# A graph layer's first product with the normalised input, from fp16 high and low parts in place of fp32

### What is the reference?

```python
xn = _layernorm(x)                                   # x: 3125 x 256
# two graph convolutions: h = relu(A (xn W1) + b1), then A (h W2) + b2
# a linear-attention mixer, with no softmax:
kv = einsum('bhsd,bhse->bhde', layernorm(xn wk.T), layernorm(xn wv.T)) / S
mix = einsum('bhsd,bhde->bhse', xn wq.T, kv) @ wo.T + bo
x = x + gcn(xn) + mix
# slice attention on layernorm(x): softmax slice weights over 8 heads x 64, tokens, output product
x = x + ffn(_layernorm(x))
```

### What was edited?

In the first stage each `xnT` tile is also written as fp16: ScalarE writes the high part (`turned_high`), VectorE the low part, the tile less its high part (`turned_low`), and the spill sends these two in place of the fp32 tile, with the same number of bytes. At the start of the slices stage `M` is scaled by a number found from its largest entry (a reduce on VectorE, a transpose and a one-column product on TensorE in the middle of the first sums, a reciprocal), `W2` by the same, and `M` is split into fp16 high and low parts. `gcn_out` then makes three fp16 matmuls for each of the two chunks in place of one fp32 matmul. The product with `W2` stays in fp32. The residual takes the scale out again. The parts lie in places of tiles that are spent by then.

```diff
@@ -112,7 +112,7 @@
             return nc.dram_tensor(name, shape, dt, kind="Internal").ap()
 
 
-        s.xnT_d = dram("xnT_spill", (NB * 128, KC * BL))
+        s.xnT_d = dram("xnT_spill", (NB * 128, 2 * KC * BL), F16)
         s.table_d = dram("table_spill", (N, HID))
         s.dinv_d = dram("dinv_spill", (N,))
 
@@ -122,19 +122,25 @@
         s.h1 = s.h1_flat[:, :].rearrange("p (b c) -> p b c", b=NB)
         s.h2 = sb("h2_parts", [BL, NB, 2 * HID], F16)
 
-        s.aggT_all = sb("agg_rows", [128, WP * BL])
+        s.aggT_all = sb("agg_rows", [128, N + 128])
         s.aggT = s.aggT_all[:, 0:N]
         s.dinvN = sb("dinv_cols", [BL, NB])
-        s.keyT = sb("keyT", [128, NB, WP], F16)
-        s.loT = sb("loT", [128, NB, WP], F16)
+        s.spent = sb("places", [128, 2 * NB * WP], F16)
+        s.keyT, s.loT = (s.spent[:, a * NB * WP:(a + 1) * NB * WP].rearrange("p (t w) -> p t w", w=WP) for a in range(2))
         s.flag = sb("covered", [128, 1], I32)
         s.ident = sb("ident", [128, 128])
         s.ones = sb("ones", [128, 128])
         s.half = sb("minus_half", [128, 1])
         s.plus = sb("plus_half", [128, 1])
         s.ident16 = sb("ident16", [128, 128], F16)
-        s.iotaW = sb("iotaW", [128, BL, 2], F16)
-        s.sb1 = sb("scaled_b1", [BL, HID])
+        s.iota_all = sb("iotaW", [128, 256], F16)
+        s.iotaW = s.iota_all[:, 0:2 * BL].rearrange("p (c n) -> p c n", n=2)
+        s.sb1_all = sb("scaled_b1", [128, HID])
+        s.sb1 = s.sb1_all[0:BL, :]
+
+        s.M16 = [[s.iota_all[:, :], s.sb1_all[:, :].bitcast(F16)],
+                 [s.aggT_all[:, N:N + 128].bitcast(F16), s.spent[:, 4 * KC * BL:4 * KC * BL + D]]]
+        s.M_small = sb("M_scale", [128, 4])
         s.inv_s = sb("inv_scale", [128, 1])
         s.M = sb("M", [128, KC, D])
         s.bsum = sb("b2_bo", [BL, D])
@@ -276,6 +282,7 @@
     xin = take(s, BL, [XU, D])
     xn = take(s, BL, [4, D])
     xnT = take(s, 128, [U, KC * BL])
+    xnT16 = take(s, 128, [U, 2 * KC * BL], F16)
     st = take(s, BL, [3, 6])
     mv = take(s, BL, [4, 2])
     shift = take(s, BL, [4])
@@ -374,6 +381,7 @@
     deg_mm, deg_sb, deg_sum, flag_mm, flag_r, dinv_r, W1_r = (
         sem(x) for x in ("degmm", "degsb", "degsum", "flag", "flagr", "dinv", "W1s"))
     clipped, made, logits, biases = sem("clip"), sem("made"), sem("logits"), sem("biases")
+    xh_r, xl_r = sem("xh"), sem("xl")
     top_r, top_mm, scale_r, wc_hi, wc_lo = sem("top"), sem("topmm"), sem("scale"), sem("wchi"), sem("wclo")
     s.prepared = sem("prepared")
     s.hot = semaphore(nc, s, "bc_hot")
@@ -382,7 +390,7 @@
     ROW, TOP, DEG = 128, 256, 400
     CHECKED = NB + 5
     FIRST_HOTS = (20, 21, 23, 24)
-    s.hots = s.aggT_all[:, :].bitcast(F16).rearrange("p (k g c w) -> p k g c w", k=2, g=WP // 2, w=2)
+    s.hots = s.aggT_all[:, 0:WP * BL].bitcast(F16).rearrange("p (k g c w) -> p k g c w", k=2, g=WP // 2, w=2)
     SPLIT_AT = 18
     LAST = NB + 7
 
@@ -421,8 +429,8 @@
             sp.dma_start(xin[:, i % XU, :], t["x"][i * BL:(i + 1) * BL, :]).then_inc(loaded[i % XU], 16)
 
         def spill(i):
-            sp.wait_ge(xnT_r, i + 1)
-            sp.dma_start(s.xnT_d[i * 128:(i + 1) * 128, :], xnT[:, i % U, :]).then_inc(spilled[i % U], 16)
+            sp.wait_ge(xl_r, i + 1)
+            sp.dma_start(s.xnT_d[i * 128:(i + 1) * 128, :], xnT16[:, i % U, :]).then_inc(spilled[i % U], 16)
 
         def load_weight(*names):
             for name in names:
@@ -583,6 +591,11 @@
             dve.scalar_tensor_tensor(s.h1[:, i, HID:2 * HID], hraw[:, i, :], s.dinvN[:, i:i + 1], s.h1[:, i, 0:HID],
                                      ALU.mult, ALU.subtract).then_inc(lo_r, 1)
 
+        def turned_low(i):
+            dve.wait_ge(xh_r, i + 1)
+            dve.tensor_tensor(xnT16[:, i % U, KC * BL:], xnT[:, i % U, :], xnT16[:, i % U, 0:KC * BL],
+                              ALU.subtract).then_inc(xl_r, 1)
+
         def first_hots(g):
 
 
@@ -644,6 +657,8 @@
                 normalise(k - 6)
             for i in halves(k - 1):
                 split_low(i)
+            if 4 <= k < NB + 4:
+                turned_low(k - 4)
             if k == 5:
                 dve.wait_ge(sc_row, 1)
                 for j in range(KC):
@@ -743,8 +758,14 @@
             act.wait_ge(tp_r, i + 1)
             if i >= U:
                 act.wait_ge(hmm_r, i - U + 1)
+                act.wait_ge(xl_r, i - U + 1)
+            act.activation(xnT[:, i % U, :], bank(s, TP, 128, 0, KC * BL), ACT.Copy).then_inc(xnT_r, 1)
+
+        def turned_high(i):
+            act.wait_ge(xnT_r, i + 1)
+            if i >= U:
                 act.wait_ge(spilled[i % U], 16 * (i // U))
-            act.activation(xnT[:, i % U, :], bank(s, TP, 128, 0, KC * BL), ACT.Copy).then_inc(xnT_r, 1)
+            act.activation(xnT16[:, i % U, 0:KC * BL], xnT[:, i % U, :], ACT.Copy).then_inc(xh_r, 1)
 
         def squares(i):
             act.wait_ge(kvmm_r, i + 1)
@@ -791,6 +812,8 @@
                 features(i)
             if 1 <= k <= NB:
                 normal(k - 1)
+            if 3 <= k < NB + 3:
+                turned_high(k - 3)
             if k == SPLIT_AT:
                 act.wait_ge(dinv_r, 2)
             for i in halves(k):
@@ -1368,9 +1391,9 @@
     adj = s.adj[0:BL, 0:NB * N].rearrange("p (j h d) -> p j h d", j=NB, d=BL)
     spare = s.h1_flat[:, :].bitcast(F32)
     base = FREE + CHUNK * D
-    xnT = [s.keyT[:, :, :].rearrange("p t w -> p (t w)").bitcast(F32)[:, 0:KC * BL],
-           s.loT[:, :, :].rearrange("p t w -> p (t w)").bitcast(F32)[:, 0:KC * BL],
-           piece(s, base, 128, [KC * BL])]
+    xnT = [s.spent[:, 0:2 * KC * BL], s.spent[:, 2 * KC * BL:4 * KC * BL],
+           piece(s, base, 128, [2 * KC * BL], F16)]
+    top, top1, inv_M, scale_M = (s.M_small[:, a:a + 1] for a in range(4))
     yT = [piece(s, base + (1 + a) * KC * BL, 128, [2 * KC * BL], F16) for a in range(2)]
     sw16 = [piece(s, base + 3 * KC * BL + a * INNER, BL, [2 * INNER], F16) for a in range(2)]
     assert base + 3 * KC * BL + 2 * INNER <= REGION
@@ -1386,9 +1409,11 @@
 
     CV, G2, TP, LG, UTB, SWT = [0, 1], 2, 3, 4, 5, 7
     names = ("conv", "scaled", "rowsin", "w2", "x2", "st", "mv", "ve", "rstd", "y", "tp", "yT", "lgmm", "lg", "mx",
-             "sub", "ex", "sm", "rc", "sw", "swt", "swT", "ut", "acc", "xb", "yh", "yl", "swh", "swl", "zeroed")
+             "sub", "ex", "sm", "rc", "sw", "swt", "swT", "ut", "acc", "xb", "yh", "yl", "swh", "swl", "zeroed",
+             "top", "topmm", "scale", "Mhi", "Mlo")
     (conv, scaled, rows_in, w2_r, x2_r, st_r, mv_r, ve_r, rstd_r, y_r, tp_r, yT_r, lgmm_r, lg_r, mx_r,
-     sub_r, ex_r, sm_r, rc_r, sw_r, swt_r, swT_r, ut_r, acc_r, xb_r, yh_r, yl_r, swh_r, swl_r, zeroed) = (sem(x) for x in names)
+     sub_r, ex_r, sm_r, rc_r, sw_r, swt_r, swT_r, ut_r, acc_r, xb_r, yh_r, yl_r, swh_r, swl_r, zeroed,
+     top_r, top_mm, scale_r, M_hi, M_lo) = (sem(x) for x in names)
     s.ut_done, s.total_done, s.lg_done, s.yT_done, s.swT_done = acc_r, ut_r, lg_r, yT_r, swT_r
     loaded = [sem(f"inx{u}") for u in range(8)]
     loaded_t = [sem(f"int{u}") for u in range(3)]
@@ -1466,6 +1491,9 @@
             if i == NB - 3:
                 mixing.take_products(act)
 
+        act.wait_ge(scale_r, 2)
+        for k in range(KC):
+            act.activation(s.M16[0][k], s.M[:, k, :], ACT.Copy, scale=scale_M).then_inc(M_hi, 1)
         slots(4, (3, weights_high), (1, y_high), (1, turned), (2, exponent), (4, weights_turned), (4, token_weights))
 
     def vector(dve):
@@ -1485,7 +1513,8 @@
         def residual(i):
             dve.wait_ge(w2_r, i + 1)
             dve.wait_ge(xb_r, i + 1)
-            dve.tensor_tensor(x2_at(s, i), bank(s, G2, BL, 0, D), x2_at(s, i), ALU.add).then_inc(x2_r, 1)
+            dve.scalar_tensor_tensor(x2_at(s, i), bank(s, G2, BL, 0, D), inv_M[0:BL, :], x2_at(s, i), ALU.mult,
+                                     ALU.add).then_inc(x2_r, 1)
 
         def statistics(i):
             dve.wait_ge(x2_r, i + 1)
@@ -1533,6 +1562,21 @@
             dve.scalar_tensor_tensor(heads(lg[i % 3]), heads(lg[i % 3]), SW_SCALE, bc(rc[i % 3], G),
                                      ALU.mult, ALU.mult).then_inc(sw_r, 1)
 
+
+        dve.tensor_reduce(top, s.M[:, :, :].rearrange("p k n -> p (k n)"), AX.X, ALU.max,
+                          apply_absolute_value=True).then_inc(top_r, 1)
+        dve.wait_ge(top_mm, 1)
+        dve.tensor_reduce(top1[0:1, :], bank(s, TP, 1, 0, 128), AX.X, ALU.max).then_inc(top_r, 1)
+        dve.wait_ge(top_mm, 2)
+        dve.tensor_scalar(inv_M, bank(s, TP, 128, 128, 1), 1e-30, 1.0 / LIMIT, ALU.max, ALU.mult).then_inc(scale_r, 1)
+        dve.wait_ge(scale_r, 1)
+        dve.reciprocal(scale_M, inv_M).then_inc(scale_r, 1)
+        dve.wait_ge(scale_r, 2)
+        dve.tensor_scalar(s.W2[:, :], s.W2[:, :], scale_M, None, ALU.mult).then_inc(M_lo, 1)
+        for k in range(KC):
+            dve.wait_ge(M_hi, k + 1)
```

(15 more changed lines are left out.)

### What does the profiler show before the change?

The page is one execution under the profiler, slowest core; times in us unless marked ns, Lnnn a source line. Parts: engine busy times, 40 slices in busy tenths (PEclk is TensorE's granted clock), DMA queues, the critical chain, the costliest instruction groups (busy, mean ns, idle before and its releaser), DMA issues. The chain is left out here.

```text
span 505.2 us, 10415 instructions
## 1 busy us (share of the span) xinstructions
PE 454.2 (90%) x3948; PEld 335.7 (66%) x3948; DVE 359.6 (71%) x715; ACT 242.8 (48%) x523; POOL 238.5 (47%) x317
## 2 busy tenths in 40 slices
PE   3578999997999999999599899999999987697995
PEld 2235576666999999999445456565656565365995
DVE  4454767955699999995005989888888899956332
ACT  3325746654688888887101344434444444553000
POOL 3787868641123232222103666666767676630000
PEclk9969999997799999999899999999999999999999
DMA  4535321012000000000132110123111110000232
GB/s 136 157 64 120 113 76 43 32 41 3 1 2 3 3 1 3 3 2 3 62 119 62 42 34 28 42 77 89 29 43 42 33 40 1 0 1 2 77 99 81
DMA packets 26001, 22.85 MB, mean 45 GB/s; under 512 B 6862, under 2 KB 25083, under 8 KB 25820
## 3 DMA queue, kind: packets, MB, share of 16 engines
q1 hardware_dynamic: 21738, 17.98, 13.0%
q10 hardware_dynamic: 3250, 3.20, 2.0%
q0 software_dynamic: 960, 0.96, 0.8%
HBM read 15.71 MB, written 6.41 MB: 44 GB/s over the span
## 5 line engine op out<-in xcount | busy, mean ns | idle before, releaser
L1144 ACT ACTIVATE adj<-PS 125x500 f16<-125x500 f32 (+1 forms) x175 | 89.5, 569 | 16.5 <-PE PS L1173 16.5
L1185 PE MATMUL PS<-h_parts,adj 125*125 125x128 f16 x1250 | 91.9, 222 | 1.2 <-DVE yz L1105 1.2
L1589 PE MATMUL PS<-adj,h_parts 125*128 125x500 f16 (+1 forms) x350 | 82.7, 357 | 4.7 <-PEq L156 4.7
L1185 PEld LDWEIGHTS PS<-h_parts,adj 125*125 125x125 f16 x1250 | 81.7, 138 | 1.5 <-issue 1.4
L1098 DVE TENSOR_TENSOR agg_rows<-iotaW,loT 128x750 f16<-128x750 f16 x96 | 57.7, 602 | 8.0 <-PE PS L1173 7.9
L1173 PE MATMUL PS<-agg_rows 128*125 128x125 f16 x625 | 59.8, 230 | 0.5 <-ACTq L73 0.5
L1589 PEld LDWEIGHTS PS<-adj,h_parts 125*128 125x128 f16 x350 | 32.5, 98 | 36.3 <-issue 6.6
L875 PE MATMUL PS<-adj 128*125 128x512 f32 x100 | 52.4, 649 | 3.6 <-ACT adj L747 2.9
L1098 DVE TENSOR_TENSOR agg_rows<-iotaW,keyT 128x750 f16<-128x750 f16 x96 | 54.8, 571 | 0.0
L1117 POOL TENSOR_TENSOR h_parts<-yz,h_parts 125x128 f16<-125x128 f32 x25 | 22.3, 891 | 68.4 <-ACT h_parts L1152 68.4
L476 POOL TENSOR_TENSOR adj<-adj,minus_half 125x9 f32<-125x9 f32 (+2 forms) x30 | 47.6, 1585 | 14.7 <-DVE adj L572 12.0
(11 more groups left out here) (223 smaller groups left out, 799.4 us busy)
## 6 DMA issues: line engine op xcount, KB each, us to landing
adj<-in_x SPq DMA_DIRECT2D x50, 125.0 KB
xnT_spill<-adj SPq DMA_DIRECT2D x25, 125.0 KB, 2.3
out<-adj ACTq DMA_DIRECT2D x25, 125.0 KB
agg_rows<-dinv_spill SPq DMA_DIRECT2D x1, 1562.5 KB, 7.7
keyT<-xnT_spill SPq DMA_DIRECT2D x9, 125.0 KB, 2.0
loT<-xnT_spill SPq DMA_DIRECT2D x8, 125.0 KB, 2.0
adj<-xnT_spill SPq DMA_DIRECT2D x8, 125.0 KB, 2.1
adj<-in_wkvT SPq DMA_DIRECT2D x1, 512.0 KB, 5.3
```

The source lines that it names most:

```text
L1144: act.activation(dst, src, ACT.Copy).then_inc(copied, 1)
L1185: mm = pe.matmul(dst, s.adj[0:BL, bass.ds((t - 2) * N + h * BL, BL)], s.h1[:, h, p * HID:(p + 1) * HID], start=(h == 0 and p == 0), stop=( ...
L1589: mm = pe.matmul(bank(s, CV[c % 2], 128, 0, n * BL), s.h2[:, h, p * HID:(p + 1) * HID], adj[:, c * CHUNK:c * CHUNK + n, h, :], start=(x == ...
```

### How fast was the old version?

| what | us |
|---|---|
| time, median of 3 runs (506.68 to 511.45) | 506.79 |
| time of the profiled execution | 506.94 |
| its span | 505.2 |
| TensorE busy | 454.2 (90%) |
| VectorE busy | 359.6 (71%) |
| ScalarE busy | 242.8 (48%) |
| GpSimd busy | 238.5 (47%) |
| first stage, from the timeline | 0 to about 126 |
| slices stage, from the timeline | 249.3 to about 453 |

### What did the forecast say?

The prediction took TensorE to bound the slices stage until about 403 us, then VectorE, and TensorE mostly to pace the first stage; 506.8 - 3 + 0.6 + 2 gave about 506 us, range 501.5 to 510.5.

### Did it help?

Change in run time: +0.74%.

| | kernel before | changed kernel |
|---|---|---|
| median, us | 507.29 (504.06 to 515.73, 22 runs) | 513.32 (505.57 to 517.13, 22 runs) |
| ratio | | 1.0074, 95% interval 1.0048 to 1.01 |
| span of the profiled execution, us | 505.2 | 511.2 |
| its mean granted TensorE clock | 0.969 | 0.954 |
| first product of the stage behind the first, us | 119.4 | 124.9 |

The ratio leaves out executions more than 1.5% above the fastest of their kernel and the medians don't, so the medians lie further apart (1.2%) than the ratio says. The change made the kernel slower, by 0.7% to 1.2%.

What follows compares the result with a forecast made beforehand.

Steps and rivals of the forecast that it cites:

- The first stage costs 2 us: First stage: ScalarE copy and VectorE subtraction, about 9 us on each engine, mostly hide behind TensorE; 2 us counted as lost.
- The way to the other side: First stage: if most early slots and the full VectorE window pay both new operations, it loses 7 us, ending near 511.
- The product with M falls from 0.86 to 0.66 us a tile: Slices stage: six fp16 matmuls of 0.11 us each replace the product with M, 0.20 us less a tile.
- Of that, 3 us reach the end: Slices stage: about 19 tiles before 403.61 us make 3.8 us; VectorE leaves room for most, so 3 us gained.
- Scaling and splitting M is hidden but for 0.6 us: First sums, 12.15 us of TensorE: the work hides, except the fp32 transpose and one-column product, 0.6 us on TensorE.
- The sum: Whole kernel: 506.8 - 3 + 0.6 + 2, about 506 us; within 1% had chance 0.70.

### Why was the prediction wrong?

**The main cause.** The changed kernel (median 513.32 us, against 507.29) lost its time in the first stage to TensorE's clock. In its profile the stage behind the first began at 124.9 us in place of 119.4, and the 5 us went in three slots (a slot is one turn of that stage's loop over the tiles), where TensorE was granted half its clock (0.57, 0.51 and 0.57 of full in 37 to 41, 44 to 47.4 and 78 to 82 us; 1.00 in the same windows before). The four matmuls of a key and value projection took 3.36 to 3.49 us there in place of 1.93, and ScalarE and VectorE stood mostly idle behind them. With 30 extra TensorE products in two gaps, and all of the change left in, the clock stayed at 1.00 from 20 to 118 us, the three slots took 5.4 us less, and the median fell from 513.32 to 507.05 us. About 1.5 us of that came from a stretch of half clock, 23 to 33 us, that both kernels have. Behind the first stage the two profiles nearly even out: the stages before the slices gave 1.0 us back, the first sums lost 1.7 us (half clock until 259 us), the slots of the slices stage gained 1.9 us and what follows lost 2.1 us, so that the output began 6.4 us later.

**What triggers it.** With only ScalarE's 0.4 us copy added to the kernel before, which nobody read, the kernel took 515.88 us, against 507.07 for the kernel before beside it, and the clock was 0.958 or less in all of four runs; with copy and subtraction 516.12 us; with the whole change but these two, 508.28 us. So the trigger is in the first stage's new operations, and the copy suffices (5.3 us of its 8.8 lie in the first stage by its profile, 3 us in the next, where half clock lasted longer). With the subtraction alone added to the kernel before, the profile shows the same three slow slots. All five profiles with one or both new operations and no extra products have them (the change, the change with the operations later in the slot, both alone, the copy alone, the subtraction alone), and neither of the two without (the kernel before, the change without the two). TensorE already idles much just before these slots: from 20 to 34 us the kernel before kept it busy for 7.44 of 14 us at a mean clock of 0.63. The Trainium skill (TensorE: Matmul & The Clock Gate, Part 1: The HAM clock gate) says "the default state is throttled, and activity releases the throttle", and that where the switch falls varies from run to run. The traces agree with the first: the extra products held the clock at 1.00. With the second they fit, no more: executions of the very same kernel before had mean clocks from 0.942 to 0.976, but each kernel has one profile, so no two runs show where the switches fell.

**What stays open.** How the new operations bring the clock down: which detail of TensorE's rhythm decides is not shown. The suspicion was that ScalarE's new copy, by delaying its copy of a folded weight, made TensorE's wait for that weight too long (1.73 us in place of 1.43). It fell: with the new operations moved to the end of their slots the wait was 1.43 us as before, and the clock still dropped, while with the extra products a wait of 1.73 us is there, near 39 us, and the clock held. The kernel with the operations moved took 510.34 us, between the two, and kept the high clock in 2 of 10 runs. How often the subtraction alone costs time isn't settled either (505.71 to 518.45 us in four runs): in its profile the three slots were slow, and the stage behind, at full clock from 119 to 140 us, made the loss good.

**Step by step.**

- *The first stage costs 2 us, near 88 to 101 us where VectorE is full, and in the first slots.* Wrong in mechanism and in size. The work as such cost next to nothing: at full clock the last eight slots, in which VectorE is full, took 30.73 us before and after, with some 0.4 us more on ScalarE and on VectorE in each, and of the earlier ones two grew by 0.4 and 0.3 us and a later one shrank by 0.7. Three slots before 82 us did lose, 5 us in the profile, by TensorE's clock and not by the work. The prediction had no term for the clock, though the page before showed it below full in the first stage, 0.63 from 20 to 34 us in its windows; this step failed and moved the result out of the range.
- *The way to the other side: both new operations paid in most early slots, 7 us, near 511.* Close in time by luck, and wrong in cause: the work was hidden, and its effect on TensorE's clock was not.
- *The product with M falls from 0.86 to 0.66 us a tile.* Right: it takes 0.66 us in the changed kernel's chain of waits.
- *Of that, 3 us reach the end.* Too much. The prediction held TensorE to be the pace until about 403 us. With the shorter product the chain left TensorE much earlier and ran through VectorE's logits and normalisation and GpSimd's low part, so that twelve slots of the slices stage, by the starts of their products with M, took 7.18 us each in place of 7.25: 0.07 of the 0.20 us. From the end of the first sums to the logits with which the chain before leaves TensorE (403.61 us there, 407.93 after) the gain was 1.9 us (140.25 against 142.14). Behind them 2.1 us were lost again, where half clock showed between 463 and 468 us in this profile and did not before. Whether the change brings that stretch isn't shown: between 435 us and the output, half clock lasts about 7 us in all four profiles with the new slices stage, and about 3.4 us in two and 7 us in two of the four with the slices stage of before.
- *Scaling and splitting M is hidden but for 0.6 us.* Right at like clock: with only the slices stage changed, and the first stage without the two operations, the first sums grew from 12.15 to 12.81 us. In the changed kernel's profile they took 13.87 us, with the clock at half until 259 us.
- *The sum, 506 us in 501.5 to 510.5.* At a like clock the net of the sum, nearly nothing, came out: runs at a mean clock of 0.957 to 0.961 have medians of 510.94 us before (5 runs) and 510.92 us after (8 runs). Part of that is luck, since the 2 us for the first stage's work and most of the 3 us of gain were both missing. What changed is how often a run is granted more: 24 of 33 runs had 0.967 or more before, 1 of 22 after.

### What carries over to other kernels?

Work that hides in the idle time of ScalarE or VectorE can still cost time if TensorE, half idle and waiting for them, is pushed to a lower granted clock: read the clock row of the page in latency-bound stretches, and count a kernel whose clock already dips there as one that can dip more. When a stage is late, compare its slots at full clock first: if they agree, look for the stretches where the clock differs. A few spare products in TensorE's gaps, into a place nobody reads, are a cheap test of such a cause, and here they gave the time back.

### What was not expected of the hardware?

- One ScalarE copy of 128x250 (0.41 us) per slot made the kernel 1.6% slower (1.011 to 1.0213), while the first stage's last eight slots, at full clock, took 30.72 us against 30.73.
- 30 extra fp32 products, 7.0 us of TensorE, made the changed kernel 6 us faster.
- The granted clock varies between executions of one kernel (0.942 to 0.976 for the kernel before, one core each of two chips), and the time goes with it, from 505 to 518 us.
